# Graph attention with a sparse edge list: edge scores moved to the end of a step, searches and collection to its start, and four staging buffers in the projection

## The chip, the cores and the metric

The kernel runs on one core of one Trainium2 chip. The metric is the device time of one execution in microseconds (us). The profile is one execution, taken by the hardware profiler; its engines are TensorE (PE, with its weight loads as PEld), VectorE (DVE), ScalarE (ACT), GpSimd (POOL) and SyncE (SP, which only issues transfers here).

## What is computed

One graph attention layer with a residual, on x of 8192 rows by 256 columns and an integer adjacency matrix adj of 8192 by 8192 of which about one entry in 2048 is 1:

```python
h = relu(layernorm(x))
z = h @ W                                   # 256 x 256
t = tanh(z + b); e = t @ a                  # one score per node
mask = (adj > 0) & (sum(t, axis=1) != 0)
scores = where(mask, e[None, :], -1e30)
w = where(mask, exp(scores - rowmax(scores)), 0)
out = x + (w / max(sum(w), 1e-30)) @ z
```

## The kernel before

Rows are worked on in 64 tiles of 128 rows. A row of adj is read as two halves of 4096 columns, so there are 128 halves, each a transfer of 2 MB from SP into one of three buffers (`adj_sb`, L286). About four entries of a row are edges, so the kernel finds the edges, makes a list of them, fetches the rows of z that they point to, and works on these alone.

**The projection** (the loops over `NP` = 32 pairs of tiles) makes z and e. For pair j: POOL normalises (L333), PE transposes (`turn`, L513), DVE copies with a ReLU (`copy_hT`, L729), PE multiplies by W (`multiply`, L524), ACT copies the product into a staging buffer (`stage_z`, L430), POOL adds the bias (`add_bias`, L344), ACT takes the tanh (L439), DVE the product with a (`dot_a`, L735), and after every second pair DVE writes the scores of four tiles (`scores`, L743 to L747) beside z and POOL stores the four tiles, a "quad" of 516 KB, into a table in device memory (`store`, L350). There are two staging buffers, so the first pair of quad q waits in `stage_z` (L429) until quad q - 2 has been stored. 24 of the 128 halves are read, packed and searched within the projection (`masked_early`, `packed_early`).

**From a half to a list of edges.** ACT turns a half into a bf16 mask (`scan`, L417), into one of three buffers. PE packs the mask of a tile's two halves by matmuls with powers of two (`pack`: two matmuls L497 for a tile's first half, then eight matmuls L501 for each half). DVE takes the largest values of the packed tile (`search`, four MAX8 of L650) and, once per group of two tiles, decodes them into column numbers and a count (`collect`, L659 to L691). `find` is `search`, and `collect` after a group's last tile. There are 33 groups: 31 of two tiles and the last two tiles alone.

**The steps of the main loop** run k from -2 to 33, with three or four halves a step (`halves_before`: 100 halves over 30 steps, then two a step). A step works on three or four groups at once, each at another stage:

- group k+2: `prefix` (PE, L534) sums the counts; `lay_out` (DVE, L798 to L806) makes a band matrix that says which edge stands in which place; `look_up` (PE, L541) fetches the list entry of each place; `select` (DVE, L752 to L761) turns them into row numbers `idx`; then POOL issues ten indirect transfers (`gather`, L396) that fetch the rows of the table into one of three slots (`NS`).
- group k+1: `edge_rows` (DVE, L767) makes the matrix that takes a place back to its row.
- group k: `score_edges` (DVE, L773 and L776) waits for the gather and spreads the edges' scores; `scores_back` (PE, L551) brings them to the rows; `row_max` (DVE, L782 to L792) takes the maximum; `max_out` (PE, L560) sends it to the edges; `less_max` (DVE, L813 to L817) subtracts; `exponent` (ACT, L446); `weigh` (DVE, L822) forms the weighted matrix.
- group k-1: `sum_edges` (PE, L570) sums the weighted rows, `finish` (DVE, L829 to L834) divides and adds x, and ACT issues the output (`store`, L452).

Each engine has an order written out by hand. In a step before the change they are:

- PE: scores_back(k), one pack, max_out(k), sum_edges(k-1), prefix(k+2), one pack, look_up(k+2), the other packs. The packs of a step are half a tile behind the scans of the same step (`packed_in`).
- DVE: score_edges(k), row_max(k), a search and collection if the first pack ended a tile, less_max(k), finish(k-1), lay_out(k+2), edge_rows(k+1), select(k+2), weigh(k), the other searches and collections.
- ACT: three scans, exponent(k), the issue of the output of group k-1, a fourth scan if the step has one. It is the same after the change.
- POOL: the gathers, in order of the groups. SP: the loads of adj, each as soon as a scan has freed its buffer.

Of the kernel before, what the change touches and what calls it, by code (L numbers as in the profile page):

```python
# [5 lines left out]
def gnn_layer(nc: bass.Bass, x: bass.AP, adj: bass.AP, W: bass.AP, b: bass.AP, a: bass.AP, out: bass.AP):  # L6
# [5 lines left out]
    P = 128  # L12
# [24 lines left out]
    QUAD = 4  # L37
# [15 lines left out]
    SETS = [range(0, 8), range(8, 24), range(24, T)]  # L53
    NA = 3
    NS = 3
    NBAND = 3
    HALVES = 2 * T
    EARLY = 24
# [2 lines left out]
    def early_halves(j):  # L61
        return EARLY * max(0, j - 3) // (NP - 3)
# [6 lines left out]
    def masked_early(j):  # L69
        return range(early_halves(j), early_halves(j + 1))  # L70

    def packed_early(j):
        return range(max(0, early_halves(j) - 1), max(0, early_halves(j + 1) - 1))

    def masked_in(k):
        return range(halves_before(k), halves_before(k + 1))

    def packed_in(k):
        def upto_half(n):
            return HALVES if n == HALVES else n - 1  # L80
        return range(upto_half(halves_before(k)), upto_half(halves_before(k + 1)))

    def tiles_of(halves):
        return [h // 2 for h in halves if h % 2 == 1]
# [9 lines left out]
    with ExitStack() as ctx:  # L94
# [63 lines left out]
        def carve(shape):  # L158
            size = 1
            for n in shape:  # L160
# [2 lines left out]
            taken[0] += size  # L163
            return view

        stage = carve([2, QUAD, TW]).rearrange("p (s i c) -> p s i c", s=2, c=TW)
        norm, zb, th = [carve([2, 2, D]).rearrange("p (u i d) -> p u i d", u=2, d=D) for i in range(3)]
        hT = carve([2, 2 * D]).rearrange("p (u c) -> p u c", u=2)
        w_sb = carve([DK, D]).rearrange("p (k d) -> p k d", d=D)
        bias, avec = carve([D]), carve([D])  # L170
# [6 lines left out]
        hsum, escore, epen = [work[:, 1, 2 * QUAD * i:2 * QUAD * (i + 1)].rearrange("p (s i) -> p s i", s=2)  # L177
                              for i in range(3)]

        late = work[:, 1, :]  # L180
        g_ident, g_ones = late[:, 0:P], late[:, P:2 * P]
# [37 lines left out]
        th_ready = sem("th_ready")  # L219
        dotted = sem("dotted")  # L220
        staged = sem("staged")
        stored = [sem(f"stored{i}") for i in range(2)]
# [93 lines left out]
        def _(pool):  # L316
# [20 lines left out]
            def add_bias(j):  # L337
                pool.wait_ge(z_staged, j + 1)
                if j >= 2:
                    pool.wait_ge(th_ready, j - 1)  # L340
                if j == 0:
                    pool.wait_ge(params_in, 32)
                i = 2 * (j % 2)
                nc.gpsimd.tensor_tensor(zb[:, j % 2, :, :], stage[:, j // 2 % 2, i:i + 2, 0:D],  # L344
                                        bias.unsqueeze(1).broadcast_to([P, 2, D]), op=ALU.add)\
                  .then_inc(zb_ready, 1)

            def store(q):
                pool.wait_ge(staged, q + 1)
                pool.dma_start(table_q[q], stage[:, q % 2, :, :]).then_inc(stored[q % 2], 16)  # L350

            normalise(0)
            normalise(1)
# [31 lines left out]
            for i in range(2):  # L385
                pool.wait_ge(stored[i], 16 * (NQUAD // 2))
            last_row = pool.alloc_register("last_row")
            pool.reg_mov(last_row, N - 1)

# [21 lines left out]
        @block.scalar  # L411
        def _(act):
            def scan(h):
                act.wait_ge(adj_in[h % NA], 16 * (h // NA + 1))
                if h >= NA:
                    act.wait_ge(packed_ready, h - NA + 1)
                nc.scalar.activation(mask[:, h % NA, :], adj_sb[:, h % NA, :], ACT.Relu,  # L417
                                     accum_out=halfdeg[:, h % 2, h // 2:h // 2 + 1]).then_inc(masked, 1)

            def root(s):  # L420
                act.wait_ge(var_ready, s + 1)
                nc.scalar.activation(std[:, SETS[s][0]:SETS[s][-1] + 1], var[:, SETS[s][0]:SETS[s][-1] + 1], ACT.Sqrt)\
                  .then_inc(std_ready, 1)

            def stage_z(j):
                q, i = j // 2, 2 * (j % 2)
                act.wait_ge(z_psum, j + 1)
                if i == 0 and q >= 2:
                    act.wait_ge(stored[q % 2], 16 * (q // 2))  # L429
                nc.scalar.copy(stage[:, q % 2, i:i + 2, 0:D], pz[j % 2].rearrange("p (i d) -> p i d", d=D))\  # L430
# [24 lines left out]
            root(1)  # L455
            stage_z(0)
            for j in range(NP):
                tanh(j)
                if j + 1 < NP:
                    stage_z(j + 1)  # L460
                for h in masked_early(j):
                    scan(h)
                if j == 7:
                    root(2)

            for k in range(FIRST, LAST + 2):
# [12 lines left out]
            count = act.value_load(ntiles[0:1, 0:1], min_val=0, max_val=T)  # L479
            with act.If(count > 0):  # L480
                with act.Fori(0, count) as r:
                    act.wait_ge(g_nmax, r + 1)
                    nc.scalar.activation(g_w_f, g_w_f, ACT.Exp, bias=nmax[:, 0:1],
                                         accum_out=den[:, :]).then_inc(g_w, 1)

        @block.tensor
        def _(pe):
# [91 lines left out]
            for j in range(NP):  # L579
                if j + 1 < NP:  # L580
                    multiply(j + 1)
                if j + 2 < NP:
                    turn(j + 2)
                for h in packed_early(j):
                    pack(h)

            pe.wait_ge(consts, NCONST - 1)
            pe.wait_ge(z_staged, NP)
            for k in range(FIRST, LAST + 2):
                halves = packed_in(k)  # L590
                if 0 <= k <= LAST:
                    scores_back(k)
                for h in halves[:1]:
                    pack(h)
                if 0 <= k <= LAST:
                    max_out(k)
                if k >= 1:
                    sum_edges(k - 1)
                if k + 2 < NGRP:
                    prefix(k + 2)  # L600
                for h in halves[1:2]:
                    pack(h)
                if k + 2 < NGRP:
                    look_up(k + 2)
                for h in halves[2:]:
                    pack(h)

            pe.wait_ge(lost_ready, 1)
# [34 lines left out]
        def _(dve):  # L643
# [96 lines left out]
            def scores(q):  # L740
# [6 lines left out]
                v.tensor_tensor(stage[:, s, :, E], escore[:, s, :], epen[:, s, :], op=ALU.add).then_inc(staged, 1)  # L747

            def select(g):
                n = NG * len(groups[g])  # L750
# [96 lines left out]
            for j in range(NP):  # L847
# [15 lines left out]
            for t in tiles_of(packed_early(NP - 1)):  # L863
                find(t)
            for k in range(FIRST, LAST + 2):
                early, later = tiles_of(packed_in(k)[:1]), tiles_of(packed_in(k)[1:])
                if 0 <= k <= LAST:
                    score_edges(k)
                    row_max(k)
                for t in early:  # L870
                    find(t)
                if 0 <= k <= LAST:
                    less_max(k)
                if k >= 1:
                    finish(k - 1)
                if k + 2 < NGRP:
                    lay_out(k + 2)
                if 0 <= k + 1 < NGRP:
                    edge_rows(k + 1)
                if k + 2 < NGRP:  # L880
                    select(k + 2)
                if 0 <= k <= LAST:
                    weigh(k)
                for t in later:
                    find(t)

            v.tensor_tensor(lost[:, 1, :], halfdeg[:, 0, :], halfdeg[:, 1, :], op=ALU.add)
            v.drain()
# [75 lines left out]
```

## Time and profile before

| | before |
|---|---|
| median of 3 runs | 1084.77 us (1080.68 to 1086.35) |
| the profiled execution, its own time | 1086.17 us |
| its span, first to last instruction | 1084.3 us |
| busy: PE / DVE / ACT / POOL | 67% / 54% / 48% / 41% |
| mean granted TensorE clock | 0.791 of 2.4 GHz |
| transfers | 328.97 MB, mean 303 GB/s over the span |

A busy share is a mean over stages. The projection lasts until about 231 us, two preparing steps and the wait for the first gather until 277 us, the steps with reading until about 1005 us, and the last steps, with nothing left to read, until the end.

### The profile page before, as it was taken

How to read it: one execution, taken by the hardware profiler on the slowest of the kernel's cores; microseconds unless marked ns; L12 is line 12 of the kernel's file. 1: busy time of each engine (PE TensorE's matmuls, PEld its weight loads, DVE VectorE, ACT ScalarE, POOL GpSimd, SP SyncE). 2: the span in 40 equal slices, each digit the busy share in tenths (PEclk: the TensorE clock that was granted, in tenths of full speed). 3: DMA queues.
4: the chain of work that ended last, by engine and by line, in shares of the span. 5: the costliest groups of instructions: out<-in, count | busy, mean ns of one | idle time of the engine just before them, and what ended most of it. 6: DMA issues, size and time to landing. Idle time of an engine off the chain costs nothing.

```text
span 1084.3 us, 11761 instructions
## 1 busy us (share of the span) xinstructions
PE 727.2 (67%) x3469; PEld 484.7 (45%) x3524; DVE 584.8 (54%) x2259; ACT 524.7 (48%) x456; POOL 442.4 (41%) x461
## 2 busy tenths in 40 slices
PE   3675767565567866767766767567678667687664
PEld 2453444332345544445444445444455444454453
DVE  4744453346464655555745556655536555557633
ACT  1456566486564634535643545545446445355100
POOL 5533333325344454444444444544434544444520
PEclk8887888877777877878977878878778778789767
DMA  9785797699999897887987978987978978787210
GB/s 349 290 310 220 268 347 270 235 344 425 411 415 355 329 412 293 332 308 283 368 346 282 362 271 319 414 318 277 357 269 335 406 284 335 302 292 284 58 39 21
DMA packets 43649, 328.97 MB, mean 303 GB/s; under 512 B 10070, under 2 KB 10862, under 8 KB 27200
## 3 DMA queue, kind: packets, MB, share of 16 engines
q1 hardware_dynamic: 21168, 277.36, 65.6%
q0 software_dynamic: 17664, 42.45, 10.9%
q10 hardware_dynamic: 4752, 8.39, 2.0%
q8 instruction: 29, 0.48, 0.2%
q14 instruction: 36, 0.29, 0.1%
HBM read 317.51 MB, written 16.84 MB: 308 GB/s over the span
## 4 chain that ended last, share of the span: by engine, by line
PE 32%; DVE 25%; DMA 15%; issue 11%; DVEq 7%; POOL 5%; ACT 4%; ACTq 0%; POOLq 0%
PE pz L551 11%; PE pT L570 10%; PE packed L501 9%; DMA table<-slots 8%; DMA slots<-table,idx 6%; POOL slots L396 4%; DVE work L767 4%; DVE work L822 3%; DVE vals L650 3%; ACT mask L417 2%; DVE band L806 1%; DVE rows L834 1%; DVE edge L756 1%; DVE ekey L759 1%; DVE band L802 1%
## 5 line engine op out<-in xcount | busy, mean ns | idle before, releaser
L417 ACT ACTIVATE mask<-adj_sb 128x4096 bf16<-128x4096 int32 x128 | 462.7, 3615 | 348.5 <-PE packed L501 305.0
L396 POOL DMA_INDIRECT slots<-table,idx x320 | 350.2, 1094 | 466.9 <-DVE idx L761 379.1
L501 PE MATMUL packed<-mask,shifts 128*128 128x512 bf16 x969 | 292.7, 453 | 25.3 <-ACT mask L417 19.4
L551 PE MATMUL pz<-which_e,work 128*128 128x16 f32 x640 | 131.6, 356 | 186.5 <-DVE which_e L773 186.5
L551 PEld LDWEIGHTS pz<-which_e,work 128*128 128x128 f32 x640 | 128.1, 307 | 201.9 <-DVE which_e L773 201.9
L501 PEld LDWEIGHTS packed<-mask,shifts 128*128 128x128 bf16 x1024 | 114.1, 116 | 168.4 <-issue 74.5
L570 PE MATMUL pT<-slots,work 128*128 128x257 f32 x640 | 165.1, 416 | 1.8 <-DVE work L822 1.8
L570 PEld LDWEIGHTS pT<-slots,work 128*128 128x128 f32 x640 | 132.2, 212 | 22.5 <-DVE work L822 2.4
L650 DVE MAX8 vals<-packed 128x8 f32<-128x256 f32 x256 | 91.1, 419 | 41.6 <-PE packed L501 41.6
L524 PE MATMUL pz<-slots 128*128 128x256 f32 x256 | 77.2, 455 | 32.7 <-DVE slots L729 22.0
L344 POOL TENSOR_TENSOR slots<-slots 128x512 f32<-128x512 f32 x32 | 39.1, 1222 | 134.0 <-ACT slots L430 134.0
L524 PEld LDWEIGHTS pz<-slots 128*128 128x128 f32 x256 | 58.1, 233 | 49.4 <-DVE slots L729 24.5
L782 DVE TENSOR_TENSOR sc<-pz,pen 128x32 f32<-128x32 f32 (+1 forms) x33 | 6.3, 191 | 132.3 <-PE pz L551 132.3
L497 PE MATMUL packed<-colno,share 128*128 128x512 f16 x128 | 45.5, 443 | 31.5 <-ACT mask L417 31.4
L430 ACT COPY slots<-pz 128x512 f32<-128x512 f32 x32 | 18.5, 579 | 75.0 <-DMA table<-slots 69.3
L735 DVE SCALAR_TENSOR_TENSOR slots<-slots 128x256 f32<-128x256 f32 x64 | 25.2, 430 | 53.7 <-ACT slots L439 53.6
L446 ACT ACTIVATE wt<-arg 128x10 f32<-128x10 f32 (+1 forms) x33 | 6.6, 201 | 91.2 <-DVE arg L817 91.2
L829 DVE TENSOR_SCALAR small<-pT 128x1 f32<-128x1 f32 x64 | 7.2, 152 | 79.9 <-PE pT L570 79.9
L541 PE MATMUL pz<-lists,band 128*128 128x34 f16 x320 | 13.5, 179 | 54.1 <-DVE band L806 54.1
L767 DVE TENSOR_TENSOR work<-number,owner 128x1280 f32<-128x1280 f32 (+1 forms) x33 | 47.9, 1452 | 3.0
L729 DVE TENSOR_SCALAR slots<-pT 128x512 f32<-128x512 f32 x32 | 22.0, 689 | 50.7 <-PE pT L513 45.8
L822 DVE TENSOR_TENSOR work<-work,wt 128x1280 f32<-128x1280 f32 (+1 forms) x33 | 47.7, 1445 | 0.0
(98 smaller groups left out, 636.3 us busy)
## 6 DMA issues: line engine op xcount, KB each, us to landing
adj_sb<-in_adj_dram SPq DMA_DIRECT2D x128, 2048.0 KB, 10.3
table<-slots POOLq DMA_DIRECT2D x16, 516.0 KB, 6.9
rows<-in_x_dram SPq DMA_DIRECT2D x8, 1024.0 KB, 13.4
out_dram<-rows ACTq DMA_DIRECT2D x31, 256.0 KB, 5.3
slots<-table,idx POOLq DMA_INDIRECT x320
slots<-in_L_gnn_W_dram SPq DMA_DIRECT2D x1, 256.0 KB, 5.2
out_dram<-rows ACTq DMA_DIRECT2D x2, 128.0 KB, 1.9
slots<-in_L_gnn_b_dram SPq DMA_DIRECT2D x1, 128.0 KB, 7.6
```

The costliest lines, as they stand in the source:

```text
L344: nc.gpsimd.tensor_tensor(zb[:, j % 2, :, :], stage[:, j // 2 % 2, i:i + 2, 0:D], bias.unsqueeze(1).broadcast_to([P, 2, D]), op=ALU.add)\
L396: pool.indirect_dma_start(out=slots[0:used, g % NS, i, :], out_offset=None, in_=table[:, :], in_offset=bass.IndirectOffsetOnAxis(ap=idx[0: ...
L417: nc.scalar.activation(mask[:, h % NA, :], adj_sb[:, h % NA, :], ACT.Relu, accum_out=halfdeg[:, h % 2, h // 2:h // 2 + 1]).then_inc(masked, 1)
L497: nc.tensor.matmul(packed[p][n][:, :], share[:, :], colno[:, n * BANK:(n + 1) * BANK], start=True, stop=False)
L501: last = nc.tensor.matmul(packed[p][n][:, :], shifts[:, i * NBLK // 2 + j, :], mask[:, h % NA, j * BW + n * BANK:j * BW + (n + 1) * BANK], ...
L524: last = nc.tensor.matmul(pz[u][:, i * D:(i + 1) * D], hT[:, u, i * D + c * P:i * D + (c + 1) * P], w_sb[:, c, :], start=(c == 0), stop=(c ...
L551: last = nc.tensor.matmul(es[:, i // NG, :], back[g % 2][:, i, :], which_e[:, i, :], start=(i % NG == 0), stop=(i % NG == NG - 1))
L570: last = nc.tensor.matmul(acc[i // NG][:, 0:D + 1], wback[:, i, :], slots[:, g % NS, i, 0:D + 1], start=(i % NG == 0), stop=(i % NG == NG ...
L650: last = v.max(out=vals[:, 0, p, 8 * c:8 * c + 8], in_=packed[p][c * CW // BANK][:, c * CW % BANK:c * CW % BANK + CW])
L735: last = v.scalar_tensor_tensor(th[:, j % 2, i, :], in0=th[:, j % 2, i, :], scalar=1.0, in1=avec, op0=ALU.mult, op1=ALU.mult, accum_out=es ...
L767: v.tensor_tensor(back[g % 2][:, 0:n, :], number[:, :].unsqueeze(1).broadcast_to([P, n, P]), owner[:, g % 2, 0:n].unsqueeze(2).broadcast_t ...
L822: v.tensor_tensor(wback[:, 0:n, :], back[g % 2][:, 0:n, :], wt[:, 0:n].unsqueeze(2).broadcast_to([P, n, P]), op=ALU.mult).then_inc(wback_r ...
```

## The change

On DVE a step begins with the searches and collections of the tiles that PE packed in the step before, and ends with `score_edges(k + 1)`, the edge scores of the next step. `lay_out` stands before `less_max`, `select` before `finish`. On PE a step packs the halves that ACT scans in the same step, `sum_edges` and `prefix` stand ahead of `max_out`, and the first pack behind it. In the projection the packs of pair j are those of the scans of pair j - 1, the searches those of pair j - 2. There are four staging buffers; to make room `norm` and `th` move into `work`, as do three small tiles.

```diff
+    NSTAGE = 4
...
-        stage = carve([2, QUAD, TW]).rearrange("p (s i c) -> p s i c", s=2, c=TW)
-        norm, zb, th = [carve([2, 2, D]).rearrange("p (u i d) -> p u i d", u=2, d=D) for i in range(3)]
+        stage = carve([NSTAGE, QUAD, TW]).rearrange("p (s i c) -> p s i c", s=NSTAGE, c=TW)
+        zb = carve([2, 2, D]).rearrange("p (u i d) -> p u i d", u=2, d=D)
...
+        norm, th = [work[:, 1 + i, 0:4 * D].rearrange("p (u i d) -> p u i d", u=2, d=D) for i in range(2)]
...
-                if i == 0 and q >= 2:
-                    act.wait_ge(stored[q % 2], 16 * (q // 2))
+                if i == 0 and q >= NSTAGE:
+                    act.wait_ge(stored[q % NSTAGE], 16 * (q // NSTAGE))
...
-                for h in packed_early(j):
+                for h in masked_early(j - 1):
                     pack(h)
...
-            pe.wait_ge(z_staged, NP)
+            pe.wait_ge(z_staged, NP - 1)
+            for h in masked_early(NP - 1):
+                pack(h)
             for k in range(FIRST, LAST + 2):
-                halves = packed_in(k)
+                halves = masked_in(k)
                 if 0 <= k <= LAST:
                     scores_back(k)
-                for h in halves[:1]:
-                    pack(h)
-                if 0 <= k <= LAST:
-                    max_out(k)
                 if k >= 1:
                     sum_edges(k - 1)
                 if k + 2 < NGRP:
                     prefix(k + 2)
-                for h in halves[1:2]:
+                if 0 <= k <= LAST:
+                    max_out(k)
+                for h in halves[:1]:
                     pack(h)
                 if k + 2 < NGRP:
                     look_up(k + 2)
-                for h in halves[2:]:
+                for h in halves[1:]:
                     pack(h)
...
-                    for t in tiles_of(packed_early(j - 1)):
+                    for t in tiles_of(masked_early(j - 2)):
                         find(t)
...
+            done = tiles_of(masked_early(NP - 2)) + tiles_of(masked_early(NP - 1))
             for k in range(FIRST, LAST + 2):
-                early, later = tiles_of(packed_in(k)[:1]), tiles_of(packed_in(k)[1:])
+                for t in done:
+                    find(t)
+                done = tiles_of(masked_in(k))
                 if 0 <= k <= LAST:
-                    score_edges(k)
                     row_max(k)
-                for t in early:
-                    find(t)
+                if k + 2 < NGRP:
+                    lay_out(k + 2)
                 if 0 <= k <= LAST:
                     less_max(k)
+                if k + 2 < NGRP:
+                    select(k + 2)
                 if k >= 1:
                     finish(k - 1)
-                if k + 2 < NGRP:
-                    lay_out(k + 2)
                 if 0 <= k + 1 < NGRP:
                     edge_rows(k + 1)
-                if k + 2 < NGRP:
-                    select(k + 2)
                 if 0 <= k <= LAST:
                     weigh(k)
-                for t in later:
-                    find(t)
+                if 0 <= k + 1 < NGRP:
+                    score_edges(k + 1)
```

## Rows read from the trace of the kernel before

**Rows 1.** The core's span and mean granted clock.

```profile
core 0: 1084.3 us, clock 0.791
```

**Rows 2.** The chain that ended last: start, length, work; the first and the thirtieth `scores_back`.

```profile
277.68 4.45 PE pz L551 x20
...
1005.83 4.45 PE pz L551 x20
```

**Rows 3.** Waits of DVE from 277 to 1005 us: total, times, longest.

```profile
DVE sc L782 <- PE pz L551: 119.3, 29, 4.5
...
DVE which_e L773 <- DMA slots<-table,idx: 19.0, 5, 6.4
```

**Rows 4.** Waits of ACT's staging copies over the whole span.

```profile
ACT slots L430 <- DMA table<-slots: 69.3, 13, 8.1
```

**Rows 5.** Timeline of the staging copies, pairs 6, 7, 8 and 31.

```profile
51.02 0.59 ACT L430 COPY slots<-pz 128x512 f32<-128x512 f32 x1
...
56.16 0.59 ACT L430 COPY slots<-pz 128x512 f32<-128x512 f32 x1 [0.16 <-PE pz L524]
...
68.52 0.59 ACT L430 COPY slots<-pz 128x512 f32<-128x512 f32 x1 [7.37 <-DMA table<-slots]
...
231.56 0.57 ACT L430 COPY slots<-pz 128x512 f32<-128x512 f32 x1
```

**Rows 6.** Busy time by stretch: length, engines (instructions), PE clock, DMA share, GB/s.

```profile
68.00:231.00 163.00, 105.39 (x415) 68.01 (x424) 67.88 (x286) 101.78 (x153) 57.87 (x76) 0.82 0.73 270
...
245.00:277.00 32.00, 14.91 (x63) 5.76 (x62) 16.93 (x70) 20.96 (x11) 19.03 (x19) 0.72 1.01 423
277.00:1005.00 728.00, 511.59 (x2599) 343.13 (x2642) 417.63 (x1585) 361.40 (x224) 308.77 (x283) 0.79 0.85 330
```

**Rows 7.** Timeline of one step: start, length, engine, line [idle before, releaser].

```profile
604.98 4.45 PE L551 MATMUL pz<-which_e,work 128*128 128x16 f32 x20 [6.15 <-DVE which_e L773]
...
609.53 0.19 DVE L782 TENSOR_TENSOR sc<-pz,pen 128x32 f32<-128x32 f32 x1 [4.36 <-PE pz L551]
...
612.64 0.45 PE L560 MATMUL pz<-nparts,band 128*128 128x3 bf16 x10
...
612.95 5.19 PE L570 MATMUL pT<-slots,work 128*128 128x257 f32 x20
...
617.98 0.28 PE L534 MATMUL pz<-found,upto 128*128 128x2 f32 x2
...
618.17 0.23 DVE L829 TENSOR_SCALAR small<-pT 128x1 f32<-128x1 f32 x2 [2.93 <-PE pT L570]
...
619.51 0.16 DVE L798 TENSOR_TENSOR lists<-pz,found 128x2 f16<-128x2 f32 x1
...
621.67 1.49 DVE L767 TENSOR_TENSOR work<-number,owner 128x1280 f32<-128x1280 f32 x1
621.90 1.89 PE L501 MATMUL packed<-mask,shifts 128*128 128x512 bf16 x8
623.08 0.32 DVE L752 TENSOR_TENSOR which<-nth,pz 128x160 f32<-128x160 f32 x1
...
624.76 1.49 DVE L822 TENSOR_TENSOR work<-work,wt 128x1280 f32<-128x1280 f32 x1
...
626.16 1.42 DVE L650 MAX8 vals<-packed 128x8 f32<-128x256 f32 x4
...
631.74 0.32 DVE L773 TENSOR_TENSOR which_e<-which,slots 128x160 f32<-128x160 f32 x1
```

**Rows 8.** The stretches of two `scores_back`, with the clock granted to each.

```profile
604.90:609.50 4.60, 4.52 (x21) 4.39 (x22) 0.28 (x2) 0.00 (x0) 3.38 (x5) 0.50 0.99 414
679.10:681.70 2.60, 2.45 (x21) 2.40 (x23) 0.13 (x3) 2.60 (x1) 1.99 (x3) 1.00 0.95 402
```

**Rows 9.** Timeline: a gather's first issue, and the edge scores that waited for its rows.

```profile
676.45 2.02 POOL L396 DMA_INDIRECT slots<-table,idx  x1 [9.97 <-DVE idx L761]
...
703.50 0.32 DVE L773 TENSOR_TENSOR which_e<-which,slots 128x160 f32<-128x160 f32 x1 [3.54 <-DMA slots<-table,idx]
```

More of the change, by code:

```diff
@@ L70, in masked_early @@
         return range(early_halves(j), early_halves(j + 1))
-    def packed_early(j):
-        return range(max(0, early_halves(j) - 1), max(0, early_halves(j + 1) - 1))
     def masked_in(k):
         return range(halves_before(k), halves_before(k + 1))
[L78 to L81, printed above, removed]
     def tiles_of(halves):
@@ L176, in gnn_layer @@
         msum, mdif, var, std = [work[:, 0, P + (6 + i) * T:P + (7 + i) * T] for i in range(4)]
-        hsum, escore, epen = [work[:, 1, 2 * QUAD * i:2 * QUAD * (i + 1)].rearrange("p (s i) -> p s i", s=2)
-                              for i in range(3)]
+        hsum, escore, epen = [work[:, 0, P + 10 * T + 2 * QUAD * i:P + 10 * T + 2 * QUAD * (i + 1)]
+                              .rearrange("p (s i) -> p s i", s=2) for i in range(3)]
+        norm, th = [work[:, 1 + i, 0:4 * D].rearrange("p (u i d) -> p u i d", u=2, d=D) for i in range(2)]
         late = work[:, 1, :]
@@ L221, in gnn_layer @@
         staged = sem("staged")
-        stored = [sem(f"stored{i}") for i in range(2)]
+        stored = [sem(f"stored{i}") for i in range(NSTAGE)]
         adj_in = [sem(f"adj_in{i}") for i in range(NA)]
@@ L343, in add_bias @@
                 i = 2 * (j % 2)
-                nc.gpsimd.tensor_tensor(zb[:, j % 2, :, :], stage[:, j // 2 % 2, i:i + 2, 0:D],
+                nc.gpsimd.tensor_tensor(zb[:, j % 2, :, :], stage[:, j // 2 % NSTAGE, i:i + 2, 0:D],
                                         bias.unsqueeze(1).broadcast_to([P, 2, D]), op=ALU.add)\
@@ L349, in store @@
                 pool.wait_ge(staged, q + 1)
-                pool.dma_start(table_q[q], stage[:, q % 2, :, :]).then_inc(stored[q % 2], 16)
+                pool.dma_start(table_q[q], stage[:, q % NSTAGE, :, :]).then_inc(stored[q % NSTAGE], 16)
             normalise(0)
@@ L383, in _ @@
                            allow_small_or_imprecise_dtypes=True).then_inc(consts, 1)
-            for i in range(2):
-                pool.wait_ge(stored[i], 16 * (NQUAD // 2))
+            for i in range(NSTAGE):
+                pool.wait_ge(stored[i], 16 * (NQUAD // NSTAGE))
             last_row = pool.alloc_register("last_row")
@@ L427, in stage_z @@
                 act.wait_ge(z_psum, j + 1)
-                if i == 0 and q >= 2:
-                    act.wait_ge(stored[q % 2], 16 * (q // 2))
-                nc.scalar.copy(stage[:, q % 2, i:i + 2, 0:D], pz[j % 2].rearrange("p (i d) -> p i d", d=D))\
+                if i == 0 and q >= NSTAGE:
+                    act.wait_ge(stored[q % NSTAGE], 16 * (q // NSTAGE))
+                nc.scalar.copy(stage[:, q % NSTAGE, i:i + 2, 0:D], pz[j % 2].rearrange("p (i d) -> p i d", d=D))\
                   .then_inc(z_staged, 1)
@@ L746, in scores @@
                                 op=ALU.add)
-                v.tensor_tensor(stage[:, s, :, E], escore[:, s, :], epen[:, s, :], op=ALU.add).then_inc(staged, 1)
+                v.tensor_tensor(stage[:, q % NSTAGE, :, E], escore[:, s, :], epen[:, s, :], op=ALU.add).then_inc(staged, 1)
             def select(g):
@@ L858, in _ @@
                 if j >= 1:
-                    for t in tiles_of(packed_early(j - 1)):
+                    for t in tiles_of(masked_early(j - 2)):
                         find(t)
             dve.wait_ge(consts, NCONST - 1)
-            for t in tiles_of(packed_early(NP - 1)):
-                find(t)
+            done = tiles_of(masked_early(NP - 2)) + tiles_of(masked_early(NP - 1))
             for k in range(FIRST, LAST + 2):
-                early, later = tiles_of(packed_in(k)[:1]), tiles_of(packed_in(k)[1:])
+                for t in done:
+                    find(t)
+                done = tiles_of(masked_in(k))
                 if 0 <= k <= LAST:
-                    score_edges(k)
                     row_max(k)
-                for t in early:
-                    find(t)
+                if k + 2 < NGRP:
+                    lay_out(k + 2)
                 if 0 <= k <= LAST:
                     less_max(k)
+                if k + 2 < NGRP:
+                    select(k + 2)
                 if k >= 1:
                     finish(k - 1)
-                if k + 2 < NGRP:
-                    lay_out(k + 2)
                 if 0 <= k + 1 < NGRP:
                     edge_rows(k + 1)
-                if k + 2 < NGRP:
-                    select(k + 2)
                 if 0 <= k <= LAST:
                     weigh(k)
-                for t in later:
-                    find(t)
+                if 0 <= k + 1 < NGRP:
+                    score_edges(k + 1)
             v.tensor_tensor(lost[:, 1, :], halfdeg[:, 0, :], halfdeg[:, 1, :], op=ALU.add)
```

## Prediction

> **What bounds the kernel now.** I read the chain of waits first, then the waits, then single timelines, and the busy shares only as a check. The chain shows three stretches. From the first edge sums at 277.7 us to the thirtieth at 1005.8 us there are 29 steps in 728.1 us, 25.1 us each [rows 2]. Ahead of them lies the projection, behind them a tail of 78 us in which nothing is left to read.
>
> In the steps DVE is the engine that waits in turn with PE: 119 us for `scores_back`, once in each of 29 steps [rows 3]. The timeline of a step shows why: DVE forms the edge scores as the first thing, PE answers 4.45 us later, and only then can DVE go on; searches and collection, which need nothing of this, come last and hold back the next edge scores [rows 7]. PE stands idle 6.15 us ahead of its sums in that step. Transfers are not the limit: the 16 DMA engines are 0.85 busy there and 330 GB/s come in, against 423 GB/s at a share of 1.01 in the stretch just ahead [rows 6].
>
> In the projection ACT waits for a staging buffer: 69.3 us in 13 waits [rows 4]. Where it need not wait, a pair takes 5.1 us (51.02 to 56.16, one scan within); then pair 8 comes 12.4 us after pair 7, 7.37 of them spent on the store. From pair 8 to pair 31 there are 23 pairs in 163.0 us, 7.1 us each [rows 5].
>
> **The change part by part.** The sums are made against the profiled execution: span 1084.3 us [rows 1], own time 1086.2 us, which is 1.4 us above the median of the runs shown.
>
> *Four staging buffers.* The wait on the store two quads back becomes one four quads back, 27 us or more earlier at the present pace, while a store lands within the wait of about 7 us that is seen now. So this wait goes. What is late next: ACT itself is busy 101.8 us in the 163 us, and the transfers at a share of 0.73 would need 119 us at a full one [rows 6], 5.2 us a pair. Between that floor and the present 7.1 I take 5.8 us, nearer the floor because 5.1 was seen with no wait in it. Pair 8 then comes at 61.2 us (7.37 earlier), pair 31 at 61.2 + 23 x 5.8 = 194.6 us instead of 231.6: **37 us less**. Bounds: 51 less at the floor of transfers, 14 less if a pair keeps to 6.8 us. Packs one pair later and searches two pairs later cost nothing, since the lists are first wanted after the projection; the same last half is packed and searched just ahead of the first `lay_out` as before. Moving `norm`, `th` and the small tiles changes no instruction, and POOL's wait at the end asks for the same 16 stores.
>
> *The order of a step.* I lay out the new step from the start of `scores_back`. On DVE the searches and collection start at the same moment: a search with collection took 5.6 us (626.16 to 631.74), a second search 1.4 more, `row_max` seven small instructions, 1.4 us (my estimate from the 0.19 of its first): 7.0 to 8.4 us. On PE `scores_back`, `sum_edges` and `prefix` run without a wait: 4.45 + 5.2 + 0.3 = 10.0 us [rows 7], or 8.0 us where `scores_back` runs at 2.45 us [rows 8]. So the wait of 4.4 us for `scores_back` disappears under the searches; what `max_out` and `lay_out` wait for is the later of the two, 8.4 to 10.0 us.
>
> From there DVE goes through `lay_out`, `select`, `finish`, `edge_rows` and `weigh`, which took 8.0 us in a row (618.17 to 626.16), plus `less_max` (three small instructions, 0.75 us, an estimate) and the hand-over of the edge scores, 0.4 us. `max_out` (0.45) and one pack (1.9, or 2.5 for a tile's first half) stand ahead of `look_up` on PE, under `lay_out` and `less_max`; that leaves 0.5 us of waiting before `select`. Sum: 8.4 + 8.0 + 0.75 + 0.4 + 0.5 = 18.1 us, or 19.6 us with the slower PE. The other two or three packs (1.9 us each) run beside DVE's last 4.5 us and, where they reach past the end, beside its searches. Ahead of the sums PE then idles little.
>
> *What was hidden before.* (a) The transfers: 330 GB/s over 728 us is 240 MB, 8.28 MB a step. At 423 GB/s that is 19.6 us, at a full share of the mix seen in the loop (330 / 0.85 = 388 GB/s) 21.3 us [rows 6]. (b) The gather. Before, `select` ended about 19.8 us into the step and the rows were wanted two steps later, so the gather had 2 x 25.1 - 19.8 = 30.4 us; it was late in 5 steps, 19 us in all [rows 3]. In one of these, 27.1 us passed from the first issue to the edge scores [rows 9]. After the change `select` ends 13.5 to 15.0 us into the step, and the rows are wanted 0.4 us ahead of the step after next: a step must last (13.5 to 15.0 + 27.2 + 0.4) / 2 = 20.6 to 21.3 us. The wait stands last on DVE, with the next searches behind it, and behind these the packs, as PSUM holds two tiles. (c) ACT's order: the issue of the output waits for `finish`, now at about 16.4 us instead of 14.5, with the next step's scans queued behind it. ACT is busy 361 / 29 = 12.5 us a step, so three scans end some 6 us into the next step, ahead of `exponent` at 12 us; a fourth scan leaves 2 us. (d) SP and POOL are moved past nothing.
>
> The largest of these ends are 21.3 us twice. I take 21.7 us, 0.4 us more for steps with a fourth half, and 29 x (25.1 - 21.7) = **99 us less**. The tail has the same work and PE order that gains in one place and loses in another (`sum_edges` now ahead of `max_out`): nothing, within 3 us, as no reading covers it before or after.
>
> Sum: 1086.2 - 37 - 99 = 950 us.
>
> **A rule weighed.** The stretch before the steps moved 423 GB/s for 32 us [rows 6]. The Trainium skill, page "DMA: Bandwidth & Descriptors", section Specifications, gives about 358 GB/s as the limit of device memory for a core; this trace disagrees. By the page's figure 8.28 MB would take an estimated 23.1 us a step, and the sum would be 991 us.
>
> The gather of 27.1 us ran while the DMA engines were full, so I keep it at that in a loop that is always full. The same page of the Trainium skill, section Queues, rings and completion order, says that each DMA engine goes round its queues packet by packet, by which more loads in SP's queue would not lengthen a gather; no row shows it directly.
>
> **The rivals.**
>
> *Transfers set the step (0.20).* Saturated transfers are slower than in the short stretch, or a gather takes 32 us among them. Step (15.0 + 32 + 0.4) / 2 = 23.7 us, gain 41 us, time 1008 us. For it: DMA shares of 0.95 to 0.99 during both sums of [rows 8]. Against: the gather of 27.1 us was seen at such shares. The limit in the Trainium skill's page "DMA: Bandwidth & Descriptors" would belong to this case.
>
> *The projection keeps its pace (0.08).* The pair's round through five engines holds it at 6.8 us: 14 us less there, 973 us. For it: ACT waits for other engines too. Against: 5.1 us for pairs 6 and 7.
>
> *Slower (0.07): the gather's wait at the end of the step.* Before, the searches ran while a late gather came in; now they stand behind it, then the packs, the scans and the loads. It decides once the loop loses the projection's 37 us: a step of 25.1 + 37 / 29 = 26.4 us, a gather of 2 x 26.4 - 15.4 = 37.4 us. At 40 us a step is 27.7 us and the time 1086 + 75 - 37 = 1124 us. Against: 10 us more than seen, and a stopped loop empties the queues, which makes gathers quicker.
>
> *It does not do what it says (0.03).* The waits only change places: `max_out` waits for `row_max` behind the searches as long as PE waited before, the pairs for adj instead of the store. Then 1084 us.
>
> **How the numbers follow.** The forecast has 0.62. The predicted time is its 950 us (949 against the median). A measurement of this kernel tells about 0.5%, 5.4 us, from no change. Faster by more: 0.62 + 0.20 + 0.08 = 0.90; within: 0.03; slower: 0.07. Low end: a step of 20.9 us (122 less) and a projection at its floor (51 less): 913, so 915 us. High end: the transfers' case with a little over, 1015 us, which takes in the projection's case.
>
> **What would show it.** In the profile after: no `stage_z` wait on a store, and pair 31 near 195 us; `scores_back` every 21 to 22 us, and DVE's wait for it gone; DMA share above 0.93 in the steps; the remaining DVE waits at `lay_out` for `prefix` and at the edge scores for the gather. ACT's wait for packs should shrink. I am wrong if the edge scores wait for the gather in most steps by over 3 us, if ACT's `exponent` comes late behind scans that wait for adj, or if a pair still takes over 6.5 us.

## The result and the profile after

The changed kernel takes 910.7 us (median of 4 runs, 907.1 to 920.4) against 1082.7 us before: ratio 0.842, 95% interval 0.835 to 0.849. It is faster by 172 us where 136 were forecast, and lies 4 us below the low end of the range. Its profiled execution took 907.1 us with a span of 905.3 us, 179.0 us less than the span of [rows 1]; the working below is in spans.

The stretches that answer to [rows 6]: the projection from pair 8 to pair 31, the way to the first edge sums, the steps, the tail (length, busy time of PE, PEld, DVE, ACT, POOL with instructions, PE clock, DMA share, GB/s).

```profile
55.00:178.00 123.00, 98.22 (x440) 65.07 (x446) 84.74 (x300) 102.32 (x159) 59.41 (x76) 0.93 0.94 371
178.00:225.00 47.00, 27.67 (x99) 10.14 (x98) 20.17 (x84) 33.27 (x22) 21.59 (x23) 0.75 1.01 423
225.00:834.00 609.00, 483.06 (x2613) 336.57 (x2642) 422.54 (x1611) 357.93 (x222) 319.77 (x284) 0.84 0.98 395
834.00:905.00 71.00, 45.48 (x203) 37.10 (x204) 34.10 (x146) 6.06 (x8) 20.57 (x21) 0.72 0.15 43
```

In the steps DVE and PE do the same work as before (422.5 and 483.1 us busy against 417.6 and 511.6), in 609 us instead of 728, and the DMA share went from 0.85 to 0.98. PE ran at another clock, though: 0.84 was granted in the steps, 0.79 before [rows 6], and the same matmuls took 28.5 us less. No run holds the clock fixed, so how much of the shorter steps comes with it is not shown.

The staging copies of pairs 8 and 31, and the first and the thirtieth `scores_back`, from the timelines, answer to [rows 5] and [rows 2].

```profile
55.09 0.57 ACT L424 COPY slots<-pz 128x512 f32<-128x512 f32 x1
...
177.65 0.57 ACT L424 COPY slots<-pz 128x512 f32<-128x512 f32 x1
...
225.22 1.96 PE L545 MATMUL pz<-which_e,work 128*128 128x16 f32 x16 [1.45 <-DVE which_e L767]
...
834.72 1.60 PE L545 MATMUL pz<-which_e,work 128*128 128x16 f32 x8 [4.68 <-DVE which_e L767]
```

So a pair takes (177.65 - 55.09) / 23 = 5.33 us (7.1 before), a step 609.5 / 29 = 21.0 us (25.1 before). Where the 179.0 us come from: 53.9 by pair 31, 1.5 lost on the way to the first edge sums, 118.6 in the 29 steps, 7.9 behind them.

The waits of DVE and of ACT in the steps (total, times, longest), which answer to [rows 3]:

```profile
DVE lists L792 <- PE pz L528: 69.8, 22, 5.7
DVE which_e L767 <- DMA slots<-table,idx: 53.7, 19, 10.7
DVE sc L776 <- PE pz L545: 8.9, 4, 3.2
...
ACT wt L440 <- DVE arg L811: 85.3, 25, 8.6
ACT mask L411 <- DMA adj_sb<-in_adj_dram: 84.2, 42, 3.3
ACT mask L411 <- DVE rows L828: 80.2, 24, 3.7
ACT mask L411 <- PE packed L495: 3.6, 1, 3.6
```

ACT's waits for packs and for `finish` in the steps before:

```profile
ACT mask L417 <- PE packed L501: 305.0, 56, 13.3
...
ACT mask L417 <- DVE rows L834: 11.9, 7, 1.9
```

DVE's wait for `scores_back` went from 119.3 to 8.9 us. In its place it waits for `prefix` and for gathers. ACT no longer waits for packs. It waits for `less_max`, for adj, and 80.2 us for `finish`, since the next scans stand behind the issue of the output. What this order of ACT costs was not tried.

One step on the timeline (start, length, engine, line):

```profile
581.88 0.33 DVE L767 TENSOR_TENSOR which_e<-which,slots 128x160 f32<-128x160 f32 x1 [3.48 <-DMA slots<-table,idx]
...
582.26 4.45 PE L545 MATMUL pz<-which_e,work 128*128 128x16 f32 x20 [6.08 <-DVE which_e L767]
...
586.55 5.94 PE L564 MATMUL pT<-slots,work 128*128 128x257 f32 x20
...
592.64 0.17 DVE L792 TENSOR_TENSOR lists<-pz,found 128x2 f16<-128x2 f32 x1 [4.44 <-PE pz L528]
...
594.77 0.42 PE L535 MATMUL pz<-lists,band 128*128 128x34 f16 x10 [0.17 <-DVE band L800]
...
596.83 0.17 DVE L755 TENSOR_SCALAR idx<-ekey 128x10 uint32<-128x10 f32 x1
...
601.22 0.32 DVE L767 TENSOR_TENSOR which_e<-which,slots 128x160 f32<-128x160 f32 x1
```

The step is laid out as forecast: the sums run in a row, `lay_out` follows 10.4 us after their start (10.0 forecast with the slower `scores_back`), `select` ends at 14.7 us (15.0), the next edge scores come at 19.0 (19.6).

### The profile page after: what moved, and what is told of

Its sections match the earlier page's. It is cut to its first block, busy times and chain, and to the rows that moved or that the text cites. A ratio compares the mean times of both kernels' runs of the same rounds, so it can differ in the third digit from the quotient of the medians.

```text
span 905.3 us, 11774 instructions
## 1 busy us (share of the span) xinstructions
PE 687.3 (76%) x3483; PEld 473.2 (52%) x3524; DVE 598.1 (66%) x2259; ACT 524.7 (58%) x456; POOL 451.9 (50%) x461
## 4 chain that ended last, share of the span: by engine, by line
PE 35%; DMA 17%; DVE 16%; issue 11%; POOL 9%; ACT 5%; DVEq 4%; ACTq 0%; POOLq 0%
DMA slots<-table,idx 16%; PE pT L564 15%; POOL slots L390 9%; PE pz L545 8%; PE packed L495 7%; ACT mask L411 4%; PE pz L518 3%; DVE vals L644 2%; DVE work L761 1%; DMA adj_sb<-in_adj_dram 1%; ACT work L433 1%; PE packed L491 1%; DVE work L816 1%; DVE edge L750 1%; DVE ekey L753 1%
## 5 line engine op out<-in xcount | busy, mean ns | idle before, releaser
L495 PE MATMUL packed<-mask,shifts 128*128 128x512 bf16 x983 | 252.8, 404 | 43.7 <-ACT mask L411 40.8
L564 PE MATMUL pT<-slots,work 128*128 128x257 f32 x640 | 200.0, 482 | 2.3 <-DVE work L816 2.3
L495 PEld LDWEIGHTS packed<-mask,shifts 128*128 128x128 bf16 x1024 | 101.0, 102 | 170.5 <-ACT mask L411 46.2
L545 PE MATMUL pz<-which_e,work 128*128 128x16 f32 x640 | 110.6, 321 | 92.2 <-DVE which_e L767 92.2
L564 PEld LDWEIGHTS pT<-slots,work 128*128 128x128 f32 x640 | 157.2, 251 | 33.6 <-DVE work L816 2.4
L545 PEld LDWEIGHTS pz<-which_e,work 128*128 128x128 f32 x640 | 109.5, 265 | 107.1 <-DVE which_e L767 104.6
L518 PE MATMUL pz<-slots 128*128 128x256 f32 x256 | 69.9, 421 | 25.6 <-DVE slots L723 25.6
L767 DVE TENSOR_TENSOR which_e<-which,slots 128x160 f32<-128x160 f32 (+1 forms) x33 | 10.5, 318 | 53.8 <-DMA slots<-table,idx 53.7
L327 POOL TENSOR_SCALAR work<-rows,slots 128x256 f32<-128x256 f32 x64 | 38.0, 602 | 8.4 <-DVE slots L716 7.7
L729 DVE SCALAR_TENSOR_TENSOR work<-work,slots 128x256 f32<-128x256 f32 x64 | 31.3, 525 | 7.0 <-ACT work L433 7.0
L433 ACT ACTIVATE work<-slots 128x256 f32<-128x256 f32 x64 | 25.9, 407 | 10.6 <-POOL slots L338 10.6
```

The lines of the kernel that those rows point to most:

```text
L327: last = nc.gpsimd.tensor_scalar(norm[:, j % 2, i, :], rows[:, t, :], rstd[:, t:t + 1], nmr[:, t:t + 1], op0=ALU.mult, op1=ALU.add)
L495: last = nc.tensor.matmul(packed[p][n][:, :], shifts[:, i * NBLK // 2 + j, :], mask[:, h % NA, j * BW + n * BANK:j * BW + (n + 1) * BANK], ...
L518: last = nc.tensor.matmul(pz[u][:, i * D:(i + 1) * D], hT[:, u, i * D + c * P:i * D + (c + 1) * P], w_sb[:, c, :], start=(c == 0), stop=(c ...
L545: last = nc.tensor.matmul(es[:, i // NG, :], back[g % 2][:, i, :], which_e[:, i, :], start=(i % NG == 0), stop=(i % NG == NG - 1))
L564: last = nc.tensor.matmul(acc[i // NG][:, 0:D + 1], wback[:, i, :], slots[:, g % NS, i, 0:D + 1], start=(i % NG == 0), stop=(i % NG == NG ...
```

## The experiments

All are compared with the kernel before on the same chip. A step is the time from the first to the thirtieth `scores_back`, over 29; for two kernels the times alone are told. The changed kernel was run once more beside the last two:

> The changed kernel itself, beside the next two on the same chip: 907 to 915 us in every theory.

It took 914.2 us, ratio 0.841 (0.837 to 0.844).

| kernel | time, us | ratio (95% interval) | step, us |
|---|---|---|---|
| changed | 910.7 | 0.842 (0.835 to 0.849) | 21.0 |
| four buffers, old order | 1031.8 | 0.951 (0.948 to 0.955) | 25.1 |
| new order, two buffers | 956.0 | 0.882 (0.879 to 0.884) | 20.9 |
| edge scores not a step ahead | 1070.8 | 0.986 (0.984 to 0.989) | 26.4 |
| row_max ahead of the searches | 953.7 | 0.878 (0.874 to 0.882) | |
| edge_rows twice | 930.4 | 0.858 (0.856 to 0.861) | 21.6 |
| a quarter of adj not read | 869.1 | 0.801 (0.798 to 0.805) | 19.7 |
| the same, edge_rows twice | 918.1 | 0.845 (0.841 to 0.850) | |
| a fifth of the gather left out | 896.0 | 0.826 (0.822 to 0.831) | 20.5 |
| prefix within the sums | 912.4 | 0.842 (0.836 to 0.847) | 21.2 |
| prefix within the sums, look_up first | 901.7 | 0.832 (0.829 to 0.834) | 20.8 |
| twelve halves early | 941.9 | 0.868 (0.865 to 0.872) | 22.6 |

**The two parts apart.** The buffers alone, in the kernel before (the diff is the change's own for `stage`, `norm`, `th` and `stored`):

> The old order with four staging buffers alone. Theory: the staging wait cost the projection its pace, and the steps are worth nothing to it: pair 31 moves from 231.6 to 178-186 us, the steps stay at 25.1 us, time 1082.7 - 46 to 54 = 1029 to 1037 us. Rival: the packs that PE makes half a tile behind the scans hold the pairs as well, pairs keep 6.5 us or more: 1060 us or more.

1031.8 us, with pair 31 at 175.6 us, 2 us ahead of the range expected for it. The stretches of its projection and of its steps:

```profile
55.00:180.00 125.00, 99.22 (x452) 67.16 (x451) 88.40 (x316) 106.18 (x163) 60.86 (x78) 0.92 0.94 379
...
224.00:953.00 729.00, 518.68 (x2646) 343.81 (x2645) 418.28 (x1585) 362.02 (x225) 310.84 (x283) 0.79 0.85 329
```

The projection is as short as in the changed kernel, the steps are as long as before. The order alone:

```diff
-    NSTAGE = 4
+    NSTAGE = 2
```

> The new order with two staging buffers. Theory: the steps run at 21.0 us as in the changed kernel, the projection at its old pace: 911 + 46 to 54 = 957 to 965 us. Rival: packs one pair later loosen the projection too, so that two buffers do: 930 us or less.

956.0 us, 1 us under the expected range, the steps at 20.9 us. In its projection ACT's wait for the stores is back:

```profile
ACT slots L424 <- DMA table<-slots: 57.0, 12, 8.4
```

By these two the buffers are worth 54 us and the order 130 us; together 172. They add up but for 12 us. With four buffers in both, the order is worth 121 us (1031.8 against 910.7).

**What in the order brings it.** First, the edge scores formed in their own step again, behind the searches:

```diff
                 if 0 <= k <= LAST:
+                    score_edges(k)
                     row_max(k)
...
-                if 0 <= k + 1 < NGRP:
-                    score_edges(k + 1)
```

> The changed kernel, but the edge scores of a step formed in that step, behind its searches. Theory (the edge scores formed a step ahead put PE's sums under the searches): the wait of 4.45 us comes back and sum_edges behind it delays lay_out, a step of about 25.8 us, time 907 + 30 x 4.8 = about 1050 us; gathers are never late. Rival (transfers set the step and the order matters little): 911 to 925 us.

1070.8 us, 20 us more than expected and 39 us more than the four buffers took in the old order: more than the whole gain of the order is gone, and a step is longer than before the change (26.4 us against 25.1). DVE's waits in its steps:

```profile
DVE lists L792 <- PE pz L528: 152.1, 28, 6.1
DVE sc L776 <- PE pz L545: 125.0, 29, 4.5
```

Both waits of the theory stand there, the one for `scores_back` in all 29 steps and a longer one for `prefix` behind `sum_edges`. Second, the edge scores left a step ahead, but `row_max` put ahead of the searches:

```diff
-                for t in done:
-                    find(t)
-                done = tiles_of(masked_in(k))
                 if 0 <= k <= LAST:
                     row_max(k)
+                for t in done:
+                    find(t)
+                done = tiles_of(masked_in(k))
```

> The changed kernel with row_max ahead of the searches and collections on DVE: the edge scores are still formed a step ahead, but DVE waits for scores_back with nothing under it. Theory: prefix then waits for collection until 12 us into the step, a step of about 22 us, 930 to 940 us. Rival (only forming the edge scores ahead matters, the place of the searches does not): within 5 us of the changed kernel.

953.7 us, 40 us more than the changed kernel beside it; the wait for `scores_back` is whole (from an execution of 957 us):

```profile
DVE sc L776 <- PE pz L545: 146.0, 29, 8.7
```

That is 14 us above the expected range. So forming the scores ahead is what the order stands on: without it the new order is slower than the old one. With it, but without the searches over PE's sums, about two thirds of the order's gain stay (953.7 us against 1031.8 with four buffers in the old order), and some 1.3 us of a step are lost (39.5 us over 30 steps). The other moves of the order, those of `lay_out`, `select`, `sum_edges`, `prefix` and the packs, were not tried apart.

**What sets the new step.** More work on DVE:

```diff
                     edge_rows(k + 1)
+                    edge_rows(k + 1)
```

> The changed kernel with edge_rows done twice on DVE, 1.4 us more a step. Theory (transfers set the step, DVE has slack in its waits for prefix and for the gather): 911 to 922 us. Rival (the chain over DVE and PE sets it): 30 x 1.4 = 42 us more, 953 us. Rival (the gather's way round sets it): edge_rows stands behind select, so nothing, as in the first theory.

930.4 us, between the theories: somewhat less than half of the added 42 us shows. Its steps, and DVE's waits in them:

```profile
225.00:851.00 626.00, 501.71 (x2642) 354.57 (x2642) 466.02 (x1640) 358.06 (x222) 326.46 (x285) 0.82 0.96 384
```

```profile
DVE lists L792 <- PE pz L528: 79.9, 23, 5.6
DVE which_e L767 <- DMA slots<-table,idx: 13.3, 4, 9.0
```

DVE's work grew by 43.5 us, its waits for gathers shrank by 40.4 (from 53.7), and its waits for `prefix` and `scores_back` grew by 14, with PE's clock at 0.82 instead of 0.84: 17 us in all. So the chain over DVE and PE lay close under the step, not far under it. Then less traffic (the edit also sets the rest of the buffers to zero at the start, for which the first scan waits):

```diff
-                sp.dma_start(adj_sb[:, h % NA, :], adj_t[t // QUAD, t % QUAD, h % 2])
+                sp.dma_start(adj_sb[:, h % NA, 0:KEPT], adj_t[t // QUAD, t % QUAD, h % 2][:, 0:KEPT])
```

> The changed kernel, but of each half of adj only 3072 of the 4096 columns are loaded and the rest of the buffer is zero, so a quarter of the edges is left out; every instruction on the engines stays. Theory A (transfers set the step): 5.2 + 0.8 + 0.26 = 6.3 MB a step instead of 8.28, 15.6 us at 403 GB/s, so the chain over DVE and PE takes over at 19 to 20 us: steps 1 to 2 us shorter, time 845 to 880 us, DMA share under 0.85. Rival B (the gather's way round sets it, whatever the adj traffic): steps stay at 21.0 us, 900 us or more. Rival C (the chain sets it already): the same, with the gather never late.

869.1 us, as theory A had it. Its projection and its steps:

```profile
55.00:178.00 123.00, 97.51 (x436) 65.73 (x443) 82.12 (x288) 101.06 (x157) 60.05 (x79) 0.92 0.81 291
...
225.00:797.00 572.00, 479.26 (x2617) 335.03 (x2647) 423.99 (x1616) 352.29 (x222) 324.80 (x288) 0.85 0.84 315
```

With transfers at a share of 0.84 the step is 19.7 us and gathers are late twice, the first one among them: that is the chain's own length, at a clock of 0.85. The run does not tell the load of adj from the gather, for fewer edges also mean fewer rows to fetch. The queue of POOL's transfers (packets, MB, share), in the changed kernel and here:

```profile
q0 software_dynamic: 17664, 42.45, 12.8%
```

```profile
q0 software_dynamic: 17664, 34.08, 12.3%
```

The projection did not get shorter at a share of 0.81, so transfers do not set it. Both edits at once:

> Both at once: a quarter of adj not loaded, and edge_rows done twice. Theory A says that with the transfers out of the way the chain sets the step, so that the second edge_rows costs its whole 1.4 us: 38 to 42 us more than with the quarter alone, where it cost 20 us with all of adj. Rival B: 0 to 10 us more than with the quarter alone.

918.1 us, 48 us more than with the quarter alone (0.845 - 0.801 of 1082.6), so with the transfers out of the way the added work of some 43.5 us costs its whole length; the 4 us beyond it lie within the intervals of the two ratios. Then a shorter gather (`score_edges` waits for the eight transfers that are left):

```diff
                 for i in range(NG * len(groups[g])):
+                    if i % NG == NG - 1:
+                        continue
```

> The changed kernel without the gather's fifth and tenth transfer of a group, so the places past 512 of a tile hold stale rows: eight issues instead of ten, 2.6 us less of a gather, hardly fewer bytes. Theory A (transfers set the step): DVE's 54 us of waiting for gathers shrink, the time by 0 to 6 us. Rival B (the gather's way round, two steps long): a step 1.3 us shorter, 38 us less, 870 us, or 12 us less where transfers then stop it at 20.6 us. Rival C (the chain): nothing.

896.0 us, 15 us less, more than theory A alone and near what rival B gave if transfers stop it. The steps, and the waits of DVE for gathers and of ACT for adj:

```profile
223.50:819.60 596.10, 453.37 (x2619) 295.44 (x2646) 423.87 (x1611) 361.47 (x222) 277.21 (x229) 0.90 1.00 405
```

```profile
DVE which_e L769 <- DMA slots<-table,idx: 3.4, 3, 1.6
...
ACT mask L413 <- DMA adj_sb<-in_adj_dram: 225.4, 93, 4.1
```

The DMA engines are now busy all the time, and the wait has moved from DVE's gather to ACT's loads: 20.5 us is about what 8.28 MB take at 405 GB/s. But PE's clock rose as well, to 0.90 from 0.84, and its work took 453.4 us instead of 483.1. So the run shows the floor that transfers set; how much of the way down to it came from the gather and how much from the clock, it does not show.

**Two attempts at a better order.** `prefix` between the two tiles of `sum_edges`:

```diff
                 for i in range(NG * n):
+                    if i == NG * n // 2 and g + 3 < NGRP:
+                        prefix(g + 3)
...
-                if k + 2 < NGRP:
+                elif k + 2 < NGRP:
                     prefix(k + 2)
```

> The changed kernel with prefix between the two tiles of sum_edges on PE, so that lay_out starts up to 1.6 us earlier where the sums run at the low clock; DVE's 70 us of waiting for prefix shrink by half or more. Theory A (transfers set the step): the time stays within 5 us of the changed kernel, 903 to 912 us. Rival C (the chain): a step 0.8 to 1.6 us shorter, 865 to 885 us.

912.4 us, no difference. But this does not bear out theory A, for the chain did not get shorter; `select` now waits for `look_up`, which stands behind the first pack:

```profile
DVE which L748 <- PE pz L535: 39.1, 29, 1.8
DVE lists L794 <- PE pz L528: 27.6, 18, 3.3
```

With `look_up` ahead of all packs as well:

```diff
-                for h in halves[:1]:
-                    pack(h)
                 if k + 2 < NGRP:
                     look_up(k + 2)
-                for h in halves[1:]:
+                for h in halves:
                     pack(h)
```

> The changed kernel with prefix between the two tiles of sum_edges and look_up ahead of all packs on PE, so that select, and with it the gather, comes 0.5 to 2 us earlier in a step. Theory (the gather's way round adds half a us to the 20.5 us of the transfers; prefix alone did nothing since look_up then waited behind the first pack): step 20.5 us, gather waits under 15 us, 12 to 15 us less than the changed kernel. Rival (the transfers alone set it): within 3 us of it. Rival (the chain): a step down to 19.7 us, 35 us less.

901.7 us beside 914.2 for the changed kernel: faster than both kernels, by some 10 us. The gain came near the expected 12 to 15, the reason did not: waits for gathers grew to 97 us instead of falling under 15.

```profile
226.00:826.00 600.00, 480.89 (x2642) 328.89 (x2642) 421.30 (x1610) 358.81 (x222) 322.59 (x285) 0.86 1.00 401
```

```profile
DVE which_e L767 <- DMA slots<-table,idx: 97.1, 29, 11.8
```

The transfers are full, and here their limit is seen at the gathers. From `idx` to the edge scores that waited for it, first in this kernel, then in the one with a quarter of adj not read (timelines of DVE):

```profile
508.53 0.17 DVE L755 TENSOR_SCALAR idx<-ekey 128x10 uint32<-128x10 f32 x1
...
538.03 0.32 DVE L767 TENSOR_TENSOR which_e<-which,slots 128x160 f32<-128x160 f32 x1 [2.18 <-DMA slots<-table,idx]
```

```profile
240.49 0.17 DVE L760 TENSOR_SCALAR idx<-ekey 128x10 uint32<-128x10 f32 x1
...
262.73 0.33 DVE L772 TENSOR_TENSOR which_e<-which,slots 128x160 f32<-128x160 f32 x1 [1.35 <-DMA slots<-table,idx]
```

29.3 us from the end of `idx` in the one, 22.1 us in the other. The load of the engines need not be the reason: the kernel of the second fetches about a quarter fewer bytes, and in the run with eight of ten transfers three late gathers took 22.6 to 23.5 us at a share of 1.00.

**What holds a pair of the projection.**

```diff
-    EARLY = 24
+    EARLY = 12
```

> The changed kernel with 12 instead of 24 halves read, scanned, packed and searched within the projection, the other 12 in the steps. It asks what holds a pair at 5.33 us in the changed kernel, where a quarter less of transfers made no pair shorter. Theory (ACT's own work does, 4.45 us of the 5.33): pairs 8 to 31 hold about 10 scans instead of 20, 38 us less of ACT, so a pair takes 3.5 to 4.2 us and the first edge sums start at 185 to 205 us instead of 225; the whole time stays within 890 to 935 us, as the same bytes are read later. Rival (the round over PE, DVE and POOL holds the pairs): they keep 5 us or more, the first edge sums start past 215 us and the time is 940 us or more.

941.9 us, as the rival had it, but pairs between the two, pair 8 at 54.60 us and pair 31 at 162.22, 4.68 us a pair, and the first edge sums at 213.6 us, between the two as well.

```profile
54.60 0.59 ACT L424 COPY slots<-pz 128x512 f32<-128x512 f32 x1 [0.75 <-PE pz L518]
...
162.22 0.57 ACT L424 COPY slots<-pz 128x512 f32<-128x512 f32 x1
```

```profile
55.00:145.00 90.00, 65.35 (x291) 46.57 (x296) 59.03 (x198) 57.82 (x114) 50.34 (x66) 0.93 0.69 255
...
200.00:870.00 670.00, 507.51 (x2735) 328.66 (x2761) 444.12 (x1707) 409.61 (x248) 332.38 (x292) 0.85 1.00 399
```

Taking half of the scans away gave 0.65 us a pair, less than the 1.65 us of ACT's work expected. ACT waited from 55 to 145 us for POOL's bias and for PE's product:

```profile
ACT work L433 <- POOL slots L338: 15.2, 11, 1.9
ACT slots L424 <- PE pz L518: 12.7, 7, 5.6
```

So ACT seems to hold a pair in part, and near 4.7 us the round over the other engines does; which of them was not tried. The time got 31 us longer: transfers stand partly idle in this projection (0.69), and their bytes are made up for in steps of 22.6 us at a share of 1.00.

## Why the prediction was wrong, point by point

The direction, the mechanism and the order of the terms were right; what failed is the size of three terms, and with them the sum, 43 us too small in spans (136 against 179).

**The projection: 37 forecast, 54 measured.** The step that failed here is "Between that floor and the present 7.1 I take 5.8 us". A pair took 5.33 us, nearly what the pairs without a wait in [rows 5] had shown. The floor of 5.2 us beside which I set it was that of the transfers, and transfers were not the limit: a quarter less of them left the pairs as they were. Also pair 8 came at 55.1 us, not at 61.2, as the wait of pair 4 fell away too, which I did not count. Buffers alone gave 56 us by pair 31 (175.6 against 231.6, from its timeline), so the packs made a pair later brought nothing there.

**The steps: 99 forecast, 119 measured.** 21.0 us a step instead of 21.7. The ends that I had worked out were near: the chain 18.1 to 19.6 us (19.7 measured with the traffic cut), the transfers 19.6 to 21.3 (20.5 measured at a share of 1.00). The gather's, 20.6 to 21.3, was not measured by itself. What failed is the choice among them, "The largest of these ends are 21.3 us twice. I take 21.7 us": I took the upper end of two ranges and put 0.4 us on top for steps with a fourth half. The full share of the mix in [rows 6], 388 GB/s, was too low; the loop moved 395 at 0.98.

**The tail: nothing forecast, 8 measured.** The step that failed is "nothing, within 3 us, as no reading covers it before or after". 6.4 us of them are one more step: from the thirtieth edge sums to the next it took 25.6 us before (1005.8 to 1031.4) and 19.2 after (834.7 to 853.9). It still held packs and a search, and I ended the count of steps one too early.

**The range.** Its low end was made of a step of 20.9 us, of the projection's floor, 51 us less, and of no gain in the tail. The first two came about so, 21.0 us and 54 us less; what it lacked is the tail's 8 us, without which the time lies below it.

**The rules weighed.** By the limit in the Trainium skill, page "DMA: Bandwidth & Descriptors", section Specifications, about 358 GB/s, the time would have been an estimated 991 us. The trace disagrees: with one core running the loop moved 395 GB/s over 609 us, and 405 with a fifth of the gather left out. The gather I kept at 27 us, as the one of [rows 9] had run at full engines. It came near: late gathers took 25 to 29 us in most cases after the change and 26 to 30 with `look_up` first, against 26 to 27 for four late ones before. By the same page of the Trainium skill, section Queues, rings and completion order, each DMA engine goes round its queues packet by packet; whether this is why they grew so little, no run shows.

**The rivals.** The transfers nearly set the new pace, but their floor is 20.5 us, not 23.7; the changed kernel's 21.0 us at a share of 0.98 lies half a us above it, and with `prefix` and `look_up` moved it came to 20.8. The gather's wait at the end of the step is there, 53.7 us in 19 waits, 8 of them over 3 us, but with a step of 21.0 us it is far from the 26.4 us from which it would have undone the gain. Pairs at 5.33 us rule out the projection that keeps its pace, and the 172 us the change that does nothing.

## What to carry to other kernels

When two engines answer each other once a step, look for work on the waiting engine that needs nothing of the answer, and form the question a step ahead so that this work stands over the answer; here both together were worth 120 to 130 us. The question formed ahead was worth about two thirds of that without the other; the work put first without it was slower than the old order. Lay out the new step from measured pieces, and take for the forecast the middle of the largest limit (here 20.9 to 21.0 us) rather than its upper end with a margin on top. When several limits lie within a us or two of each other, the wait that the profile names moves from engine to engine as one of them is loosened (a gather on DVE, a load on ACT); in these runs the DMA share by stage, 0.98 to 1.00, was the better sign of the transfers' limit.

## What was not expected of the hardware

How long a transfer of one size takes goes with the load of the engines. The output of a group, always 256 KB, landed 2.7 us after its issue (median) with a quarter of adj not read, 9.9 us in the changed kernel and 10.4 with `look_up` first, where the steps had shares of 0.84, 0.98 and 1.00:

```profile
out_dram<-rows ACTq DMA_DIRECT2D x31, 256.0 KB, 2.7
```

```profile
out_dram<-rows ACTq DMA_DIRECT2D x31, 256.0 KB, 9.9
```

```profile
out_dram<-rows ACTq DMA_DIRECT2D x31, 256.0 KB, 10.4
```

The share alone does not fix it, for before the change, at 0.85, the median was 5.3 us. A gather's way from its indices to its rows, with ten issues of about 1.3 us in it, spreads less: after the first two groups the late ones took 24.6 to 30.5 us in the changed kernel and with `look_up` first, and those that were not late are not seen.

The granted clock moves with the order of the work. In the steps PE's `scores_back` takes near 2.4 us at a clock of 1.00 (2.4 GHz) and near 4.45 at 0.50 (1.2 GHz) [rows 8], or something between. By the timelines the number under 3 us among the first 30 is 5 before the change, 13 after it, 5 with `edge_rows` twice and 27 with a fifth of the gather left out, at mean clocks in the steps of 0.79, 0.84, 0.82 and 0.90. What makes it rise here was not tried, and differences of a few per cent between these kernels may in part be the clock's.
